# Spectra of q and k from one matmul each, and the patch stage's triple and double steps as single operations

## The chip, the cores and the metric

One core of a Trainium2 chip runs the whole program in one launch. The metric is device time in microseconds; the engines are TensorE (PE), VectorE (DVE), ScalarE (ACT), GpSimd (POOL) and SyncE (SP), whose queue issues all DMAs.

## The reference

Input x is 8 x 64 x 256 x 256, float32, and everything is computed in float32. A first block (1x1 convolution, three depthwise convolutions, channel and spatial attention, group norm) gives x1 = x + block0(x). The second block, which the change touches, works on the group-normalised x1:

```
hidden = einsum('bchw,oc->bohw', x, w_hidden)            # 64 -> 4 x 76 channels
hdw = depthwise 3x3 of hidden
q, k, v, v_value = split(hdw, 4, axis=1)                 # 76 channels each
qf, kf = rfft2(patch(q)), rfft2(patch(k))                # 8x8 patches: 40 complex frequencies
vf = replace_denormals(rfft2(patch(v)) * fft_param)
qk = replace_denormals(qf * kf);  qka, v_a = abs(qk), abs(vf)
qkp = phase(qf) - phase(kf);      v_p = phase(vf)
out1, out2, out3 = irfft2(v_a at qkp), irfft2(qka at v_p), irfft2(qka at qkp)
out_i = layernorm(out_i) over the 76 channels, weight and bias
return einsum(concat(v_value * out_i), w_proj)           # 228 -> 64 channels
```

`replace_denormals` puts 1e-10 where a real or imaginary part lies between -1e-10 and 1e-10.

## The kernel before, in words

The program loops over the 8 images. For each it runs the first block with the image resident in SBUF, stores x1 to DRAM, and then runs the patch stage: 128 steps of 512 pixels (8 rows by 64 columns, that is four groups of 128 pixels with two patches each). Every engine has its own program of the step, a function `layer1(m, s, g)`, and works on several steps at once: in turn m, TensorE convolves and transforms step m, and transposes and projects step m - 3; its inverse transform, and VectorE's deviations, belong to step m - 2; guard, cross products and norms to step m - 1. The engines meet by semaphores alone; within an engine the order of the calls in `layer1` is the order of the work. `bodies` writes out the first and last steps and loops over the middle in groups of eight.

TensorE, in turn m (L722): `conv` writes hdw of the four pixel groups into PSUM banks 0 to 3 (sixteen matmuls, and at its end four with half the rows, L676); `transpose_cat` (twelve, into banks 4, 0, 1); `idft` (three outputs, banks 5 to 7, a real and an imaginary matmul each, L650 and L651); `dft` (L688: six matmuls, real and imaginary of q, k and v, 80 rows each, 40 frequencies of two patches, into banks 2, 3, 0, 1, 2, 3); `project` (L718). A float32 matmul shows as two records. `dft` needs all four evacuations of hdw, `transpose_cat` needs `cat_done` and, for its second and third part, the first two evacuations, whose banks it takes over.

ScalarE (L925) takes the thresholds (L867, L870: what lies over the threshold, for the guard), the logarithm, exponential and square of the layer norm's variances (`rstds`), the normalising of the next rows (L850, in three steps of four), a copy of v_value, the squares of the guarded spectra (L885, L887), the four evacuations of the convolution (L860), those of the transposes (L916), the logs (L903), the squares of the deviations (L899, three), the evacuation of the four spectra of q and k (L923) and the root (L909).

VectorE (L1370) takes, in this order: `spectra` (L1276 to L1287), `residual1` (L1367), `normalised` (two Newton operations on 128 x 12 and three products, L1346 to L1356), `guard` (L1252: one operation for q and k, one for v), `crossed`, `norms`, in every second step one statistics operation of the next image (L1081), `deviations` (for each of the three outputs a sum over channels, L1331, and a subtraction, L1333), `log_sums`, `gated` (L1320, three), `variances` (L1338, and L1341 for the epsilon), `v_times_param` (L1297, two). GpSimd does nothing in the patch stage.

The setup runs once: SP issues 33 loads (L363), and TensorE's and VectorE's setup work waits for all of them.

## Time and profile before

| what | value |
|---|---|
| median of 3 runs | 27163.17 us (27160.27 to 27168.4) |
| profiled execution, its own time | 27167.3 us |
| its span | 27165.5 us |
| PE busy | 25201.5 us, 93% of the span |
| DVE busy | 24012.8 us, 88% |
| ACT busy | 18651.0 us, 69% |
| POOL busy | 1396.3 us, 5% |
| mean granted TensorE clock | 0.966 |

Busy is the time in which an engine has at least one instruction recorded. The records of TensorE overlap, so the sum of its durations is more than its busy time. The page shows the share of each engine over the span; the windows show it for a stretch; a list in order of time shows starts and durations and, in brackets, how long the engine was idle before and who ended that. A row of the windows gives the stretch, its length, the busy time of PE, PEld (weight loads), DVE, ACT and POOL with the number of instructions, the granted clock, the DMA engines' share and GB/s.

### The profile page before, as it was taken

Reading aid. Unit: us, or ns where it says so; the run is one execution under the profiler, and the core shown is the slowest. Engines: PE = TensorE matmul, PEld = TensorE weight load, DVE = VectorE, ACT = ScalarE, POOL = GpSimd, SP = SyncE. Lnnn points to the kernel's source line nnn. Section 1 sums busy time; section 2 is a strip of 40 time slices with the busy share of each in tenths; the row PEclk is TensorE's granted clock in tenths of the full one; section 3 lists DMA queues with packets and bytes.
Section 4 is the critical chain, followed back from the end, with each engine's and each line's share of the span. In section 5 each row is a group of like instructions: output and inputs, shape, how many; then the busy total and the mean of one; then the engine's idle time right before and its main releaser. Section 6 shows DMA issues by size and latency. Waiting matters only on the chain.

```text
span 27165.5 us, 392186 instructions
## 1 busy us (share of the span) xinstructions
PE 25201.5 (93%) x108858; PEld 15962.0 (59%) x108858; DVE 24012.8 (88%) x43712; ACT 18651.0 (69%) x32088; POOL 1396.3 (5%) x1028
## 2 busy tenths in 40 slices
PE   6799997999979999799997999979999799997999
PEld 2466644666446664566645666456664566645666
DVE  6799987999879998799987999879998799987999
ACT  3577766777667776677766777667776677766776
POOL 0100001000010001100011000110001100011000
PEclk9899998999989999899998999989999899998999
DMA  2222212222122221322213222132221322113221
GB/s 50 73 48 49 48 33 76 50 48 50 29 75 49 48 49 28 77 48 49 48 27 81 48 49 48 23 81 49 48 48 26 84 49 48 44 25 84 49 48 45
DMA packets 1187602, 1379.58 MB, mean 51 GB/s; under 512 B 52202, under 2 KB 1120342, under 8 KB 1120982
## 3 DMA queue, kind: packets, MB, share of 16 engines
q1 hardware_dynamic: 1187159, 1374.72, 21.4%
q8 instruction: 150, 2.46, 0.0%
q14 instruction: 293, 2.40, 0.0%
HBM read 1104.11 MB, written 270.34 MB: 51 GB/s over the span
## 4 chain that ended last, share of the span: by engine, by line
issue 84%; PE 10%; POOL 2%; SPq 1%; DMA 1%; ACT 1%; DVE 0%; POOLq 0%; ACTq 0%; DVEq 0%
PE psum L671 3%; POOL arena L967 2%; PE psum L688 1%; PE psum L672 1%; SPq L414 1%; PE psum L628 1%; PE psum L718 1%; PE psum L650 1%; PE psum L651 1%; PE psum L709 1%; DMA arena<-in_x 1%; SPq L423 1%; PE psum L676 1%; ACT arena L817 0%; POOL arena L976 0%
## 5 line engine op out<-in xcount | busy, mean ns | idle before, releaser
L671 PE MATMUL psum<-WA,arena 128*128 128x304 f32 x24576 | 7073.0, 424 | 239.8 <-ACT arena L850 239.8
L671 PEld LDWEIGHTS psum<-WA,arena 128*128 128x128 f32 x24576 | 4594.2, 190 | 2113.6 <-issue 628.8
L1156 DVE SCALAR_TENSOR_TENSOR arena<-arena,tap_w 128x512 f32<-128x512 f32 x4096 | 3094.9, 756 | 145.4
L850 ACT ACTIVATE arena<-arena,cols 64x2048 f32<-64x2048 f32 (+1 forms) x768 | 3072.5, 4002 | 158.3 <-DVE arena L1242 133.8
L885 ACT ACTIVATE arena<-arena 80x1216 f32<-80x1216 f32 x1024 | 1246.7, 1218 | 2232.9 <-DVE arena L1252 2232.5
L672 PE MATMUL psum<-WB,arena 128*128 128x304 f32 x8192 | 2766.1, 419 | 0.0
L899 ACT ACTIVATE arena<-arena 128x304 f32<-128x304 f32 x3072 | 1402.7, 457 | 1697.0 <-DVE arena L1333 1697.0
L1252 DVE SCALAR_TENSOR_TENSOR arena<-arena 80x1216 f32<-80x1216 f32 (+1 forms) x2048 | 2165.3, 1096 | 2.4 <-ACT arena L867 2.4
L688 PE MATMUL psum<-arena,FR 128*80 128x304 f32 x6144 | 2126.7, 427 | 16.3 <-ACT arena L860 15.1
L766 ACT ACTIVATE arena<-psum,cols 64x512 f32<-64x512 f32 (+1 forms) x3312 | 2078.2, 649 | 32.2
L650 PE MATMUL psum<-arena,GR 80*128 80x304 f32 x6144 | 2090.5, 422 | 0.0
L651 PE MATMUL psum<-arena,GI 80*128 80x304 f32 x6144 | 2084.0, 421 | 0.0
L688 PE MATMUL psum<-arena,FI 128*80 128x304 f32 x6144 | 2071.2, 419 | 0.0
L672 PEld LDWEIGHTS psum<-WB,arena 128*128 128x128 f32 x8192 | 1558.4, 190 | 540.9 <-issue 2.5
L1331 DVE TENSOR_REDUCE arena<-psum 128x4 f32<-128x304 f32 x3072 | 1446.2, 471 | 394.6 <-PE psum L651 319.8
L967 POOL TENSOR_TENSOR arena<-arena 128x512 f32<-128x512 f32 x512 | 651.9, 1273 | 21793.9 <-ACT arena L786 21793.9
L709 PE MATMUL psum<-consts,arena 128*128 128x128 f32 (+1 forms) x12288 | 1600.3, 281 | 158.9 <-DVE arena L1356 141.9
L718 PE MATMUL psum<-arena,WP 128*64 128x256 f32 (+1 forms) x12288 | 1722.5, 399 | 5.4 <-ACT arena L916 5.4
L571 PE MATMUL psum<-arena,K 128*128 128x512 f32 x3840 | 1710.2, 591 | 0.0
L709 PEld LDWEIGHTS psum<-consts,arena 128*128 128x128 f32 (+1 forms) x12288 | 1288.9, 130 | 609.2 <-issue 460.1
L916 ACT ACTIVATE arena<-psum 128x512 f32<-128x512 f32 (+1 forms) x3072 | 1590.1, 620 | 75.9 <-PE psum L709 75.9
L860 ACT ACTIVATE arena<-psum 128x304 f32<-128x304 f32 x4096 | 1403.7, 428 | 339.1 <-PE psum L676 338.5
(162 smaller groups left out, 42244.5 us busy)
## 6 DMA issues: line engine op xcount, KB each, us to landing
arena<-x_scratch SPq DMA_DIRECT2D x1016, 512.0 KB, 7.7
arena<-in_x SPq DMA_DIRECT2D x804, 512.0 KB, 6.4
x_scratch<-arena SPq DMA_DIRECT2D x256, 512.0 KB, 9.2
arena<-x_scratch SPq DMA_DIRECT2D x512, 256.0 KB, 3.9
out<-arena SPq DMA_DIRECT2D x512, 256.0 KB, 9.1
arena<-band_scratch SPq DMA_DIRECT2D x8, 1344.0 KB, 5.8
arena<-x_scratch SPq DMA_DIRECT2D x8, 448.0 KB, 4.7
band_scratch<-arena SPq DMA_DIRECT2D x1, 1344.0 KB, 4.8
```

Of the source, the lines that this page charges most:

```text
L571: mm(o, K5[:, 1, dx, :], near[:, above:above + 2, dx:dx + W], start=False, stop=False)
L650: mm(o, GR[:, :], z[:, 0, :], start=True, stop=False)
L651: mm(o, GI[:, :], z[:, 1, :], start=False, stop=True).then_inc(idft_done, 1)
L671: mm(o, pixels(q, slice(0, 128), 0, dx), WA[:, dx, :], start=(dx == 0), stop=False)
L672: mm(o, pixels(q, slice(0, 128), 1, 0), WB[:, 0, :], start=False, stop=False)
L688: mm(psum[0:NF2, dft_bank[k], 0:SBN], (FR, FI)[k % 2][:, :], hdw[:, t % 4, :, (k // 2) * E:(k // 2) * E + E], start=True, stop=True).then_ ...
L709: last = nc.tensor.transpose(psum[0:rows, cat_bank[k], 128 * q:128 * q + 128], cat[:, t % 2, q, 128 * k:128 * k + rows], ident)
L718: last = mm(psum[64 * h:64 * h + 64, proj_bank, 0:256], WP[0:rows, k, :], catT[0:rows, k, 256 * h:256 * h + 256], start=(k == 0), stop=(k ...
L766: i = fn(ring[64 * to:64 * to + 64, slot:slot + n, 2:2 + W], c1[half, r0_:r0_ + n, :], ACT.Silu, bias=b1[half])
L850: i = fn(ynorm[p0:p1, k, a, w0:w0 + W, :], xraw[p0:p1, a].rearrange("p r w -> p w r"), ACT.Identity, bias=shift[p0:p1], scale=cols[p0:p1, ...
L1156: i = v.scalar_tensor_tensor(o, rows, tap_w[:, k:k + 1], o, ALU.mult, ALU.add)
L1252: v.scalar_tensor_tensor(z, over[:, k0:k1, :].rearrange(flat), THR, z, ALU.subtract, ALU.min).then_inc(done, 1)
```

## The change

- The forward transform: one matmul of 128 columns (`FC`) gives the real and imaginary parts of q, one those of k; v keeps one real and one imaginary matmul. Real and imaginary parts share the 128 PSUM rows, since the transform of real data holds some frequencies twice (conjugates) and some have no imaginary part. The spectra get 108 rows (`NR`) in the order `ROWS`, in place of 80: 64 with both parts, four real ones, padding, and twelve mirrored ones. ScalarE evacuates each of the two banks with four copies (real, imaginary, and the two mirrored pieces).
- The banks of the transform are 0 to 3 in order, and none is used twice in a step.
- Guard, thresholds and squares: one operation each over v, q and k. `v_times_param`, the sums and subtractions of the layer norm, squares, gating and normalising: one operation each over all banks or all three outputs. All of a triple waits for the last of three inverse transforms.
- The epsilon and the Newton step (now three operations) of the layer norm move to GpSimd, each on 128 x 12.
- VectorE's order: guard ahead of `normalised`; `log_sums` ahead of `deviations`; `v_times_param` between `deviations` and `gated`. ScalarE's: the spectrum of q ahead of the squares of the deviations, that of k behind.
- Buffers: v's spectra and the cross products go from four to two.
- Setup: `GR`, `GI` and `param` are loaded by groups of rows (28 groups, three loads each, in place of four loads), and VectorE assembles `FR`, `FI` and `FC` by groups of columns (84 scalings in place of two).

The diff, cut, with less indentation:

```diff
+NR = 108
+MIR, SRC = 96, 32
+NIM = 64
+ROWS = []
+for a_ in range(2):
+    ROWS += [(0 + 2 * a_, a_, 0, 4, 2, 0), (64 + 2 * a_, a_, 0, 4, 2, 4),
+             (4 + 14 * a_, a_, 0, 1, 8, 1), (12 + 14 * a_, a_, 0, 1, 6, 2),
+             (44 + 10 * a_, a_, 6, 1, 2, 2), (46 + 10 * a_, a_, 0, 1, 8, 3),
+             (SRC + 6 * a_, a_, 1, 1, 3, 0), (SRC + 3 + 6 * a_, a_, 1, 1, 3, 4)]
+    ROWS += [(MIR + 6 * a_ + 3 * h_ + i_, a_, 7 - i_, 1, 1, 4 * h_) for h_ in range(2) for i_ in range(3)]
...
+        spectra_vqk = carve(NR, 2 * 6 * SBN).rearrange("p (k a n) -> p k a n", k=2, a=6)
+        vspec, spec = spectra_vqk[:, :, 0:2, :], spectra_vqk[:, :, 2:6, :]
+        over = carve(NR, 6 * SBN).rearrange("p (a n) -> p a n", a=6)
...
-        dft_bank = (2, 3, 0, 1, 2, 3)
+        dft_bank = (0, 1, 2, 3)
...
+        for row, a_, ky, step, n_, kx in ROWS:
+            loads.append((param[row:row + n_, :], rows_of(io["param"], ky, step, n_, kx)))
+            for dst, name in ((GR, "GR"), (GI, "GI")):
+                loads.append((dst[row:row + n_, :], rows_of(io[name][NF * a_:NF * a_ + NF], ky, step, n_, kx)))
...
         pe.wait_ge(outs_done, b * NSB + n + 1)
+        if t >= 1:
+            pe.wait_ge(dev_done, b * NSB + n)
         for j in range(3):
...
             o = psum[:, 5 + j, 0:SBN]
...
+            z = cross[:, t % 2] if j == 2 else outs[:, t % 2, 2 * j:2 * j + 2]
...
+                pe.wait_ge(vft_done, b * NSB + n)
...
-        for k in range(6):
...
-            if k >= 4:
-                pe.wait_ge(ft_done, b * EMPTIED + out_(n, t, k - 4) + 1)
-            mm(psum[0:NF2, dft_bank[k], 0:SBN], (FR, FI)[k % 2][:, :],
...
+        for k, (matrix, part) in enumerate(((FC, 0), (FC, 1), (FR, 2), (FI, 2))):
+            if k < 2 and t >= 3:
+                pe.wait_ge(ft_done, b * EMPTIED + tout(n, t, k + 1) + 1)
+            cols_ = 128 if k < 2 else NR
+            mm(psum[0:cols_, dft_bank[k], 0:SBN], matrix[:, :], hdw[:, t % 4, :, part * E:part * E + E],
                start=True, stop=True).then_inc(dft_done, 1)
...
     def thresholds(n, t):
...
+        act.wait_ge(ft_done, b * EMPTIED + out_(n, t, 1) + 1)
         if t >= 1:
             act.wait_ge(n2_done, b * NSB + n)
...
+        act.wait_ge(vft_done, b * NSB + n + 1)
+        fn(over[:, :, :], spectra_vqk[:, t % 2], ACT.Relu, bias=edge_col[0:NR],
+           scale=STEEP).then_inc(over_done, 1)
...
     def rstds(n, t):
...
+        act.wait_ge(veps_done, b * NSB + n + 1)
         if t >= 1:
...
+            act.wait_ge(lr_pool, b * 3 * NSB + 3 * n)
+        fn(lnst[:, 2, :], lnst[:, 1, :], ACT.Ln, scale=-2.0).then_inc(lr_act, 1)
...
     def spectrum_squares(n, t):
...
+        act.wait_ge(guard_done, b * NSB + n + 1)
+        fn(squares[:, :, :], spectra_vqk[:, t % 2], ACT.Square).then_inc(sq_done, 1)
...
     def deviation_squares(n, t):
-        for j in range(3):
...
-            fn(devsq[:, j], dev[:, t % 2, j], ACT.Square).then_inc(dsq_done, 1)
+        act.wait_ge(dev_done, b * NSB + n + 1)
+        if t >= 1:
+            act.wait_ge(var_done, b * NSB + n)
+        fn(devsq[:, :], dev[:, t % 2], ACT.Square).then_inc(dsq_done, 1)
...
+    def spectrum(n, t, c):
+        if t >= 2 and c == 0:
             act.wait_ge(prod_done, b * NSB + n - 1)
-        for c in range(4):
...
-            fn(spec[:, t % 2, c, :], psum[0:NF2, dft_bank[c], 0:SBN], ACT.Copy).then_inc(ft_done, 1)
+        act.wait_ge(dft_done, b * USES + use(n, t, c) + 1)
+        z = psum[:, dft_bank[c], 0:SBN]
+        re, im = spec[:, t % 2, 2 * c, :], spec[:, t % 2, 2 * c + 1, :]
+        fn(re[0:MIR], z[0:MIR], ACT.Copy)
+        fn(im[0:NIM], z[NIM:128], ACT.Copy, scale=has_im[NIM:128])
+        fn(re[MIR:NR], z[SRC:SRC + NR - MIR], ACT.Copy)
+        fn(im[MIR:NR], z[NIM + SRC:NIM + SRC + NR - MIR], ACT.Copy, scale=-1.0).then_inc(ft_done, 1)
...
             logs(m - 1, s - 1)
+        if s < NSB:
+            spectrum(m, s, 0)
         if old:
             deviation_squares(m - 2, s - 2)
         if s < NSB:
...
+            spectrum(m, s, 1)
         if new:
             roots(m - 1, s - 1)
...
+    def variance_eps(n, t):
+        if t >= 1:
+            pool.wait_ge(lr_pool, b * 3 * NSB + 3 * n)
+        pool.wait_ge(var_done, b * NSB + n + 1)
+        pool.sem_inc(pool_go, 1)
+        nc.gpsimd.tensor_scalar(lnst[:, 1, :], lnst[:, 0, :], -0.5 / E, -0.5e-5, ALU.mult,
+                                ALU.add).then_inc(veps_done, 1)
+    def newton(n, t):
+        if t >= 1:
+            pool.wait_ge(cat_done, b * NSB + n)
+        pool.wait_ge(lr_act, b * 3 * NSB + 3 * n + 3)
+        pool.sem_inc(pool_go, 1)
+        tt(lnst[:, 5, :], lnst[:, 4, :], lnst[:, 1, :], ALU.mult).then_inc(lr_pool, 1)
+        pool.wait_ge(lr_pool, b * 3 * NSB + 3 * n + 1)
+        pool.sem_inc(pool_go, 1)
+        nc.gpsimd.tensor_scalar(lnst[:, 5, :], lnst[:, 5, :], 1.5, None, ALU.add).then_inc(lr_pool, 1)
+        pool.wait_ge(lr_pool, b * 3 * NSB + 3 * n + 2)
+        pool.sem_inc(pool_go, 1)
+        tt(lnst[:, 7, :], lnst[:, 5, :], lnst[:, 3, :], ALU.mult).then_inc(lr_pool, 1)
+    def layer1(m, s, g):
+        if s >= 3:
+            newton(m - 3, s - 3)
+        if 2 <= s < NSB + 2:
+            variance_eps(m - 2, s - 2)
+    bodies(pool, layer1, NSB, 3, LBODY)
...
     def guard(n, t):
         flat = "p a n -> p (a n)"
-        for k0, k1, over_done, done in ((0, 4, over_qk, guard_qk), (4, 6, over_v, guard_v)):
...
+        dve.wait_ge(over_done, b * NSB + n + 1)
+        z = spectra_vqk[:, t % 2].rearrange(flat)
+        v.scalar_tensor_tensor(z, over.rearrange(flat), THR, z,
+                               ALU.subtract, ALU.min).then_inc(guard_done, 1)
...
     def v_times_param(n, t):
...
-        for c in (4, 5):
...
+        if t >= 2:
+            dve.wait_ge(outs_done, b * NSB + n - 1)
+        dve.wait_ge(dft_done, b * USES + use(n, t, 3) + 1)
+        two_banks = slice(dft_bank[2], dft_bank[3] + 1)
+        v.tensor_tensor(vspec[:, t % 2].rearrange("p a (b e) -> p (a b) e", e=E),
+                        psum[0:NR, two_banks, 0:SBN].rearrange("p a (b e) -> p a b e", e=E),
+                        param[:, :].unsqueeze(1).to_broadcast([NR, 2 * BLK, E]),
+                        ALU.mult).then_inc(vft_done, 1)
...
     def gated(n, t):
...
-        for j in range(3):
...
+        dve.wait_ge(dsq_done, b * NSB + n + 1)
+        v.tensor_tensor(dev[:, t % 2], dev[:, t % 2],
+                        hdw[:, t % 4, :, 3 * E:E4].unsqueeze(1).to_broadcast([128, 3, BLK, E]),
+                        ALU.mult).then_inc(vv_done, 1)
...
     def deviations(n, t):
         if t >= 2:
             dve.wait_ge(cat_done, b * NSB + n - 1)
-        for j in range(3):
...
+        dve.wait_ge(idft_done, b * 3 * NSB + 3 * n + 3)
+        o = psum[:, 5:8, 0:SBN].rearrange("p j (b e) -> p j b e", e=E)
+        sums = lnst[:, 6, :].rearrange("p (j b) -> p j b", j=3)
+        v.tensor_reduce(sums, o, AX.X, ALU.add).then_inc(sum_done, 1)
+        dve.wait_ge(sum_done, b * NSB + n + 1)
+        v.scalar_tensor_tensor(dev[:, t % 2], bc(sums, E), -1.0 / E, o,
+                               ALU.mult, ALU.add).then_inc(dev_done, 1)
     def variances(n, t):
...
+        dve.wait_ge(dsq_done, b * NSB + n + 1)
+        if t >= 1:
+            dve.wait_ge(veps_done, b * NSB + n)
         v.tensor_reduce(lnst[:, 0, :], devsq.rearrange("p j b e -> p (j b) e"), AX.X,
                         ALU.add).then_inc(var_done, 1)
...
-        v.tensor_scalar(lnst[:, 1, :], lnst[:, 0, :], 1.0 / E, 1e-5, ALU.mult,
...
     def normalised(n, t):
...
-        v.scalar_tensor_tensor(lnst[:, 5, :], lnst[:, 4, :], -0.5, lnst[:, 1, :],
-                               ALU.mult, ALU.mult).then_inc(lr_dve, 1)
...
-        v.scalar_tensor_tensor(lnst[:, 7, :], lnst[:, 5, :], 1.5, lnst[:, 3, :],
-                               ALU.add, ALU.mult).then_inc(lr_dve, 1)
...
+        dve.wait_ge(lr_pool, b * 3 * NSB + 3 * n + 3)
         dve.wait_ge(vv_done, b * NSB + n + 1)
         if t >= 2:
             dve.wait_ge(proj_done, b * NSB + n - 1)
-        for j in range(3):
...
+        v.tensor_tensor(cat[:, t % 2, :, 0:3 * E].rearrange("p b (j e) -> p j b e", j=3), dev[:, t % 2],
+                        bc(lnst[:, 7, :].rearrange("p (j b) -> p j b", j=3), E),
+                        ALU.mult).then_inc(cat_done, 1)
...
             residual1(m - 4, s - 4, (m - 4) // 8 + 1 if isinstance(m, int) else g + (s % LBODY >= 4))
+        if 1 <= s < NSB + 1:
+            guard(m - 1, s - 1)
         if 3 <= s < NSB + 3:
             normalised(m - 3, s - 3)
         if 1 <= s < NSB + 1:
-            guard(m - 1, s - 1)
             crossed(m - 1, s - 1)
             norms(m - 1, s - 1)
         if s < NSB and s % 2 == 0:
             chunk = m // 8 if isinstance(m, int) else g
             next_stats(chunk, s % 8 // 2, b * 512 + chunk * 32 + 544)
...
-            deviations(m - 2, s - 2)
         if 1 <= s < NSB + 1:
             log_sums(m - 1, s - 1)
         if 2 <= s < NSB + 2:
+            deviations(m - 2, s - 2)
+        if s < NSB:
+            v_times_param(m, s)
+        if 2 <= s < NSB + 2:
             gated(m - 2, s - 2)
             variances(m - 2, s - 2)
...
-            v_times_param(m, s)
...
```

## Rows read from the trace of the kernel before

**Rows 1.** Windows, patch stage of the first image: length, busy us (instructions), clock, DMA.

```profile
1500.00:3500.00 2000.00, 1999.99 (x9332) 1326.90 (x9331) 1879.19 (x3447) 1490.24 (x2625) 0.00 (x0) 1.00 0.21 49
```

**Rows 2.** In order of time, TensorE, one step: start, us, line, what, count.

```profile
2006.36 0.68 PE L650 MATMUL psum<-arena,GR 80*128 80x304 f32 x2
...
2009.43 0.68 PE L688 MATMUL psum<-arena,FR 128*80 128x304 f32 x2
...
2011.48 0.72 PE L688 MATMUL psum<-arena,FR 128*80 128x304 f32 x2
2012.04 0.68 PE L688 MATMUL psum<-arena,FI 128*80 128x304 f32 x2
2012.64 1.66 PE L718 MATMUL psum<-arena,WP 128*64 128x256 f32 x12
2014.24 1.80 PE L671 MATMUL psum<-WA,arena 128*128 128x304 f32 x6
...
2022.62 1.29 PE L676 MATMUL psum<-WB,arena 64*128 64x304 f32 x8
2023.85 1.53 PE L709 MATMUL psum<-consts,arena 128*128 128x128 f32 x12
2025.21 0.68 PE L650 MATMUL psum<-arena,GR 80*128 80x304 f32 x2
```

**Rows 3.** In order of time, VectorE, one step; idle time before it in brackets.

```profile
2020.07 2.12 DVE L1252 SCALAR_TENSOR_TENSOR arena<-arena 80x1216 f32<-80x1216 f32 x2
2022.11 1.41 DVE L1262 TENSOR_TENSOR arena<-arena 80x1216 f32<-80x1216 f32 x1
...
2024.34 1.10 DVE L1306 TENSOR_TENSOR arena<-arena 80x912 f32<-80x912 f32 x1
...
2026.44 0.47 DVE L1331 TENSOR_REDUCE arena<-psum 128x4 f32<-128x304 f32 x1 [0.50 <-PE psum L651]
...
2027.97 0.47 DVE L1333 SCALAR_TENSOR_TENSOR arena<-arena,psum 128x304 f32<-128x304 f32 x1
...
2029.99 1.25 DVE L1320 TENSOR_TENSOR arena<-arena 128x304 f32<-128x304 f32 x3
...
2033.40 0.78 DVE L1276 TENSOR_TENSOR arena<-arena 80x608 f32<-80x608 f32 x1
...
2037.37 0.16 DVE L1346 SCALAR_TENSOR_TENSOR arena<-arena 128x12 f32<-128x12 f32 x1
```

**Rows 4.** In order of time, ScalarE, the same step.

```profile
2021.52 1.22 ACT L885 ACTIVATE arena<-arena 80x1216 f32<-80x1216 f32 x1 [1.04 <-DVE arena L1252]
...
2023.57 1.37 ACT L860 ACTIVATE arena<-psum 128x304 f32<-128x304 f32 x4 [0.23 <-PE psum L676]
...
2028.47 0.46 ACT L899 ACTIVATE arena<-arena 128x304 f32<-128x304 f32 x1 [0.49 <-DVE arena L1333]
...
2029.86 1.33 ACT L923 ACTIVATE arena<-psum 80x304 f32<-80x304 f32 x4
...
2034.22 0.20 ACT L877 ACTIVATE arena<-arena 128x12 f32<-128x12 f32 x1
...
2034.81 4.01 ACT L850 ACTIVATE arena<-arena,cols 64x2048 f32<-64x2048 f32 x1
```

**Rows 5.** By line: GpSimd memset (mean ns); L988, L1221 (duration ns min/median/max).

```profile
L1455 POOL MEMSET const-float32-1.0<- 128x1 f32 x1 | 0.1, 99 | 0.0
...
L988 POOL TENSOR_TENSOR arena<-arena x256: 1259/1719/1837, 1046.0 to 24671.1; 128x512 f32 x96, 128x512 f32<-128x512 f32 x32
...
L1221 DVE TENSOR_TENSOR arena<-arena x256: 664/673/1801, 1045.3 to 24672.8; 128x512 f32<-128x512 f32 x64, 128x512 f32 x64
```

**Rows 6.** In order of time, the setup: SP's first and last loads, VectorE's 64-column scalings.

```profile
1.07 0.40 SPq L363 DMA_DIRECT2D consts<-in_consts  x1
...
17.51 1.12 SPq L363 DMA_DIRECT2D W<-in_w1T  x2
...
34.97 4.14 DVE L1021 TENSOR_SCALAR arena<-arena 128x64 f32<-128x64 f32 x25
```

More of the change, by code:

```diff
@@ L97, in build @@
         WB = sb("WB", [128, 2, E4])
-        param = sb("param", [NF2, E])
+        param = sb("param", [NR, E])
         WP = sb("WP", [128, 3, C])
-        FR = sb("FR", [128, NF2])
-        FI = sb("FI", [128, NF2])
-        GR = sb("GR", [NF2, 128])
-        GI = sb("GI", [NF2, 128])
+        FC = sb("FC", [128, 128])
+        FR = sb("FR", [128, NR])
+        FI = sb("FI", [128, NR])
+        GR = sb("GR", [NR, 128])
+        GI = sb("GI", [NR, 128])
         hring = work[:, 0:HR * 260].rearrange("p (r w) -> p r w", w=260)
@@ L343, in build @@
             (whT[0:64], io["whT"]), (whT[64:128], io["whT"]),
-            (param[0:NF, :], io["param"]), (param[NF:NF2, :], io["param"]),
             (wpr, io["wpT"]), (lnw, io["lnw"]), (lnb, io["lnb"]),
@@ L347, in build, with freqs, rows_of @@
         ]
+        def freqs(a):
+            return a.rearrange("(h y x) n -> x h y n", h=2, x=5)
+        def rows_of(a, ky, step, n, kx):
+            one = a.rearrange("(y x) n -> x y n", x=5)[kx]
+            return freqs(a)[kx, :, 0, :] if step == 4 else one[ky:ky + n]
+        for row, a_, ky, step, n_, kx in ROWS:
+            loads.append((param[row:row + n_, :], rows_of(io["param"], ky, step, n_, kx)))
+            for dst, name in ((GR, "GR"), (GI, "GI")):
+                loads.append((dst[row:row + n_, :], rows_of(io[name][NF * a_:NF * a_ + NF], ky, step, n_, kx)))
         packs = []
@@ L950, in layer1 @@
                     if s < NSB:
-                        spectrum(m, s)
+                        spectrum(m, s, 1)
                     if new:
@@ L997, in _ @@
             v.memset(caw1[:, :], 0.0)
+            for a in (GR, GI, param):
+                v.memset(a[:, :], 0.0)
+            for a in (FR, FI):
+                v.memset(a[:, :], 0.0)
+            v.memset(has_im, 1.0)
             v.memset(W1[:, :], 0.0).then_inc(memset_done, 1)
@@ L1003, in _ @@
             dve.wait_ge(memset_done, 2)
+            v.memset(cols[NIM:NIM + 4, 37:38], 0.0)
             dve.wait_ge(loaded, 16 * len(loads))
@@ L1062, in _, with frequencies @@
                                 wdb[64 * q:64 * q + 64, 8, :], ALU.mult)
-            for matrix, factor in ((FR, -SCALE), (FI, -SCALE), (GR, SCALE ** -2), (GI, SCALE ** -2)):
-                v.tensor_scalar(matrix[:, :], matrix[:, :], factor, None, ALU.mult)
+            for matrix in (GR, GI):
+                v.tensor_scalar(matrix[:, :], matrix[:, :], SCALE ** -2, None, ALU.mult)
+            def frequencies(dst, c0, src, a, ky, step, n, kx):
+                f = NF * a + 5 * ky + kx
+                v.tensor_scalar(dst[:, c0:c0 + n], src[:, f:f + 5 * step * (n - 1) + 1:5 * step], -SCALE, None, ALU.mult)
+            for row, a_, ky, step, n_, kx in ROWS:
+                frequencies(FR, row, fr_in, a_, ky, step, n_, kx)
+                frequencies(FI, row, fi_in, a_, ky, step, n_, kx)
+                if row < MIR:
+                    frequencies(FC, row, fr_in, a_, ky, step, n_, kx)
+                if 4 <= row < NIM:
+                    frequencies(FC, NIM + row, fi_in, a_, ky, step, n_, kx)
             for j in range(3):
@@ L1241, in _ @@
                     v.memset(ynorm[0:64, k, 1, W + 1:W + 2, :], 0.0)
-                    last = v.memset(ynorm[64:128, k, 1, W:W + 2, :], 0.0)
+                    v.memset(ynorm[64:128, k, 1, W:W + 2, :], 0.0)
+                    for c in (1, 3):
+                        last = v.memset(spec[NIM:MIR, k, c, :], 0.0)
                 last.then_inc(ln_ready, 1)
@@ L1274, in spectra @@
                     dve.wait_ge(root_done, b * NSB + n + 1)
-                    two = [NF2, 2, SBN]
-                    v.tensor_tensor(ratio[:, :, :], n2[:, k, 2:4, :], root[:, k, :].unsqueeze(1).to_broadcast(two),
+                    two = [NR, 2, SBN]
+                    v.tensor_tensor(ratio[:, :, :], n2[:, k, 0:4:3, :], root[:, k, :].unsqueeze(1).to_broadcast(two),
                                     ALU.mult).then_inc(ratio_done, 1)
@@ L1285, in spectra @@
                         dve.wait_ge(idft_done, b * 3 * NSB + 3 * n - 3)
[L1286 removed]
+                    for j, (factor, z) in enumerate(((-0.5 * SCALE, cross[:, t % 2]), (0.5, vspec[:, t % 2]))):
                         last = v.scalar_tensor_tensor(outs[:, k, 2 * j:2 * j + 2, :],
```

130 lines of the change are left out of this document (36 added, 94 removed).

## Prediction

> **What bounds the kernel now.** I read the page's engine shares first (TensorE 93%, VectorE 88%, ScalarE 69%, GpSimd 5%), then the windows, then the lists in order of time of one step. All parts of the change that repeat lie in the patch stage: 128 steps an image, 1024 in all. In 2000 us of that stage TensorE is busy for 1999.99, VectorE for 1879, ScalarE for 1490 and GpSimd for nothing, at a granted clock of 1.00, the 2.4 GHz level [rows 1]. A matmul's recorded duration overlaps the next one's, so "busy" proves little; the starts do. One step lasts from 2006.36 to 2025.21, that is 18.85 us, and its parts leave no hole: six inverse-transform matmuls 3.07 (0.51 each), six forward ones 3.21, projection 1.60, convolution 8.38, its last eight halves 1.23, twelve transposes 1.36 [rows 2]. TensorE is the bound, and 1024 x 18.85 = 19,300 us is 71% of the span.
>
> VectorE is close behind: in one step it waits only 0.50 us for TensorE, ahead of L1331 [rows 3]. So a microsecond taken from TensorE pays only if the loop through VectorE and ScalarE also gets shorter. That loop is the inverse transform, deviations, spectra, guard, ScalarE's squares, its evacuation of the convolution (L860, queued behind the squares), TensorE's transposes (they wait for that evacuation), and the next inverse transform.
>
> **TensorE's part.** Two of six forward matmuls go: 2 x 0.51 = 1.02 us. The old fifth one waited for a bank to be evacuated: it and its partner's first half take 0.56 instead of 0.51 [rows 2]; that wait is gone, 0.05. The new step by TensorE alone is 18.85 - 1.07 = 17.78 us. A weight matrix of 128 columns instead of 80 costs nothing while its load hides behind a matmul of 0.51, as the 128-column loads of the convolution do now.
>
> **VectorE's and ScalarE's part.** VectorE takes 0.47 us for 304 elements (three in 1.25, so 0.39 each back to back), 0.78 for 608, 1.10 for 912, 1.41 for 1216 [rows 3]: 0.31 more per 304, and of each operation 0.08 lies beside the next if that waits for nothing; if it does wait, some 0.03 is added. Partitions do not enter: 80 and 128 of them cost the same at 304. Hence 1824 elements take 2.05. ScalarE takes 0.46 for 304 and 1.22 for 1216 [rows 4], hence 0.97 for 912 and 1.73 for 1824; its four PSUM copies of 304 take 1.33 together.
>
> VectorE saves about 2.0 us a step: guard 0.14, v by param 0.16, deviations 0.62, gating 0.31, normalising 0.31, and the two small Newton operations and the epsilon one 0.16 each (L1346 [rows 3]). ScalarE gains four copies (1.2) and loses 0.3 in thresholds, 0.2 in squares, 0.4 in deviation squares.
>
> Now the new step, counted from the first forward matmul (t = 0). The deviations must now wait for all three inverse banks; today L1331 starts 0.21 after its bank's last slot [rows 2, 3], so t = 0.21. Reduce 1.10, subtract 1.10: done at 2.44. The product with param follows (its matmul is done by 2.3). ScalarE squares the 912 deviations from 2.47 to 3.44 (it starts 0.03 after VectorE's end [rows 3, 4]); gating starts at 3.47, variances at 4.49, spectra at 5.51. Spectra and residual take 3.97 as now (2033.40 to 2037.37), so the guard runs from 9.48 to 11.53 and the normalising ends at 12.55. Cross products take 2.23, norms 1.13 and 0.47: 16.30. ScalarE's logs (0.71) end at 17.04, the sum of logs at 17.46, and the next deviations can start at 17.78 + 0.21 = 17.99: 0.53 to spare. On every second step the statistics of the next image fill the wait for the logs.
>
> ScalarE after its deviation squares: second spectrum copies to 4.6, root to 5.0, thresholds to 6.7, three small ones of 0.20 to 7.4, row normalising (three steps of four) 4.01 to 11.2, a copy to 11.6, squares to 13.3. Evacuation could start at 13.07 by TensorE (0.95 after the last halves begin at 12.12 [rows 2, 4]) and starts at 13.25; its first two banks are out at 13.67 and 13.98, and TensorE wants them at 13.80 and 14.26. Transposes want the normalised tile at 13.35 and have it at 12.55. So without disturbance every wait is met, the closest by 0.13 us (the first bank), and the step is 17.78.
>
> **The new cost: four tiny operations on GpSimd**, one for the epsilon and three for Newton, each on 12 elements. The trace has no such one. Below is its memset of one element, 0.10 us; above is its shortest 512-element operation, 1.26 [rows 5]. I take 0.2, as 12 is near one. Their own time has room (roots of the variance end at 7.4, the result is wanted at 11.45). But they run beside VectorE, and the rows show what that does: the same addition of 512 elements on VectorE (L1221) takes 0.67 in the median and 1.80 at most, the one on GpSimd (L988) 1.26 at least and 1.84 at most [rows 5]. 1.80 is 0.67 plus nearly a whole GpSimd operation; 1.84 is 1.26 plus nearly a whole VectorE one. One stands still until the other is through.
>
> The Trainium skill states this as a rule ("SBUF — State Buffer", section "Who interferes with whom"): a VectorE instruction with two SBUF inputs and a GpSimd instruction that reads SBUF exclude each other for the whole instruction. The extremes of the rows agree with it. By that rule the three Newton operations, which fall into spectra and guard, would wait for one another's end up to the whole guard; that is my second rival.
>
> I charge VectorE 0.2 for the epsilon operation and 0.15 for the first Newton ones: 0.35 before the guard's end. Of that 0.13 is covered and about 0.20 is left. The third Newton operation runs behind the guard at worst, 0.3: normalising has 0.8 to spare, and the tail ends at 17.46 + 0.65 = 18.11, before the deviations of such a step can start (17.98 + 0.21). **Forecast: 17.98 us a step, 0.87 less, x 1024 = 891 us.**
>
> **Setup, once.** Loads go from 33 to 113 on SP's queue (28 row groups of three replace four). The 33 take from 1.07 to 18.63, 0.53 each [rows 6]; the setup matmuls wait for the last. 80 more: 42 us (32 to 45 at the first row's 0.40 and the last row's 0.56 each). VectorE gains 82 small scalings; 25 of 64 columns take 4.14 [rows 6], 0.17 each, fewer columns rather half: 7 (5 to 14). Together 49, bounds 37 to 59. Fills and drains of eight images I cost at nothing.
>
> **Sum.** The profiled execution took 27,167.3; 27,167.3 - 891 + 49 = 26,325. It stands 4 above the median of 27,163, so 26,320.
>
> **Rivals.**
> 1. *The small GpSimd operations disturb nothing* (they fall into VectorE's waits or beside operations with a PSUM input). Then 17.78: 27,163 - 1,096 + 49 = 26,116. For it: four operations of 0.2 in 17.8 us, and VectorE has waits at the gating and logs. Against: the epsilon operation is released just as the spectra begin, with no hole behind it.
> 2. *Newton comes out only behind the guard.* VectorE's back-to-back stretch (spectra, guard) keeps GpSimd out. Two or three of the chain then run after the guard, and normalising waits some 0.3 for each, 0.9: with the 0.35 above, normalising ends at 13.8 (TensorE wants 13.35), the tail at 18.7, against 17.99. The step is 18.5, the time 27,163 - 358 + 49 = 26,854. For it: GpSimd's median of 1.72 against 1.26 shows that it loses more often than VectorE [rows 5]. Against: the residual in between reads PSUM, and each dependent VectorE operation leaves a gap in which GpSimd can start.
> 3. *Slower than before: a small GpSimd operation has a large fixed price and holds VectorE for it.* Four of them in one loop; without them the loop is 17.63, so the gain is gone at 0.3 each. Halfway between the two ends, 0.68, gives 17.63 + 2.72 = 20.35, +1.50 a step: 27,163 + 1,536 + 49 = 28,750. At the top, 1.26, it would be 22.7. For it: nothing this small but a memset is in the trace. Against: 512 elements cost 1.26, which leaves little for a fixed part if elements cost anything.
> 4. *No change*, about 27,160: the merged steps, which wait for whole triples, cost as much overlap as they save. The walk above finds only 0.13 to spare, but 0.87 would have to be lost.
>
> **Numbers.** Forecast 0.50 (17.8 to 18.25: 26,140 to 26,600), rival 1 0.22, rival 2 0.20, rival 3 0.05, rival 4 0.03. The range takes rivals 1 and most of 2: 26,070 (17.75 with 37 of setup) to 26,780. Over 0.2% (54 us, about what a measurement of this kernel can tell from no change): faster 0.92, within 0.03, slower 0.05.
>
> **What would show it.** Right: four forward matmuls of 0.51 in a row, then projection; a step of 17.8 to 18.2 between two deviations; GpSimd operations of 0.1 to 0.3 in the patch stage, some stretched by a spectra operation or the guard; the first setup matmul some 40 us later. Wrong: VectorE waiting for GpSimd ahead of normalising (rival 2); VectorE spectra operations far above 0.78 (rival 3); holes between TensorE's transposes over 0.3 us, where evacuation comes late; ScalarE's partial copies above 0.3 each; merged VectorE operations well above 1.10 and 2.05.

## The result, and the profile after

| what | before | after |
|---|---|---|
| median, beside each other on one chip | 27163.08 us (27160.27 to 27168.4, 4 runs) | 26919.42 us (26917.76 to 26926.32, 4 runs) |
| ratio, 95% interval | | 0.9911 [0.9893, 0.9928] |
| span of the profiled execution | 27165.5 us | 26916.9 us |
| step, start to start of the variances' sum (8 x 127 intervals) | 18.848 us | 18.537 us |

The change makes the kernel faster, by 0.9% where 3.1% was forecast, and the time lies outside the forecast range. The span falls by 248.6 us: 1016 intervals x 0.311 give 316 back, setup and first block cost 33.4 more (first variance sum at 1252.5 instead of 1219.1), and the seven passages from one image's last variance sum to the next one's first cost 33 together. The forecast had 891 and 49.

The windows of the patch stage after (length, then busy time of PE, PEld, DVE, ACT and POOL, granted clock, DMA), the answer to [rows 1]:

```profile
1500.00:3500.00 2000.00, 1943.34 (x9067) 1320.11 (x9066) 1777.55 (x2104) 1687.39 (x2673) 438.87 (x431) 1.00 0.21 49
```

TensorE, which had no hole before, now stands still for 57 of 2000 us. ScalarE rose from 1490 to 1687. The granted clock is 1.00 as before, the 2.4 GHz level, so it has no part in this.

TensorE after, in order of time (start, duration, line; in brackets the idle time before and who ended it), the answer to [rows 2]:

```profile
2007.56 1.09 PE L739 MATMUL psum<-consts,arena 128*128 128x128 f32 x8 [0.76 <-ACT arena L890]
2008.49 0.68 PE L681 MATMUL psum<-arena,GR 108*128 108x304 f32 x2
...
2011.56 1.19 PE L719 MATMUL psum<-arena,FC 128*128 128x304 f32 x4
2012.59 0.68 PE L719 MATMUL psum<-arena,FR 128*108 128x304 f32 x2
2013.10 0.67 PE L719 MATMUL psum<-arena,FI 128*108 128x304 f32 x2
2013.70 1.66 PE L748 MATMUL psum<-arena,WP 128*64 128x256 f32 x12
2015.30 1.80 PE L702 MATMUL psum<-WA,arena 128*128 128x304 f32 x6
...
2024.90 1.81 PE L739 MATMUL psum<-consts,arena 128*128 128x128 f32 x12
2026.55 0.68 PE L681 MATMUL psum<-arena,GR 108*128 108x304 f32 x2
...
2029.62 0.68 PE L719 MATMUL psum<-arena,FC 128*128 128x304 f32 x2
...
2042.97 0.66 PE L739 MATMUL psum<-consts,arena 128*128 128x128 f32 x4
2044.30 1.09 PE L739 MATMUL psum<-consts,arena 128*128 128x128 f32 x8 [0.67 <-ACT arena L890]
```

The forward transform is what was predicted: four matmuls, from 2011.56 to 2013.70, 2.14 instead of 3.21. The new thing is the hole of 0.67 to 0.76 us in the transposes, which wait for ScalarE's evacuation of the convolution (L890, before L860). Two of the three turns normalise rows. In the one that doesn't, from 2011.56 to 2029.62, the wait is short: the twelve transposes at 2024.90 take 1.65 up to the next inverse transform instead of 1.36 [rows 2], and the step is 18.06.

The waits of the whole execution (engine and line, whom it waited for: us in total, times, longest) say how often:

```profile
PE psum L739 <- ACT arena L890: 477.4, 730, 1.2
...
DVE arena L1359 <- ACT arena L934: 196.2, 1008, 1.8
```

ScalarE after, in order of time, one step that normalises rows, from the forward matmul at 2029.62; the answer to [rows 4]:

```profile
2030.34 0.42 ACT L949 ACTIVATE arena<-psum 96x304 f32<-96x304 f32 x1 [1.26 <-PE psum L719]
2030.77 0.51 ACT L950 ACTIVATE arena<-psum,cols 64x304 f32<-64x304 f32 x1
2031.29 0.41 ACT L952 ACTIVATE arena<-psum 12x304 f32<-12x304 f32 x1
2031.72 0.42 ACT L953 ACTIVATE arena<-psum 12x304 f32<-12x304 f32 x1
2032.16 0.96 ACT L924 ACTIVATE arena<-arena 128x912 f32<-128x912 f32 x1
2033.15 0.42 ACT L949 ACTIVATE arena<-psum 96x304 f32<-96x304 f32 x1
...
2034.97 0.46 ACT L934 ACTIVATE arena<-arena 108x304 f32<-108x304 f32 x1
2035.33 1.80 ACT L898 ACTIVATE arena<-arena,cols 108x1824 f32<-108x1824 f32 x1
...
2037.79 4.04 ACT L880 ACTIVATE arena<-arena,cols 128x2048 f32<-128x2048 f32 x1
...
2042.08 1.71 ACT L913 ACTIVATE arena<-arena 108x1824 f32<-108x1824 f32 x1
2043.82 1.37 ACT L890 ACTIVATE arena<-psum 128x304 f32<-128x304 f32 x4
```

Read the starts of the copies: 30.34, 30.77, 31.29, 31.72, and the next instruction at 32.16. That is 0.43, 0.52, 0.43 and 0.44 from start to start, 1.82 for four. Before, four took 1.33 with the last one's tail [rows 4], 0.30 from start to start: each began 0.10 before its predecessor had ended. Now each begins 0.01 after. Nothing else in this chain is far from its price (L898 1.80 for 1.73, L880 4.04 for 4.01), but the second four start the root at 5.35 after the forward matmul instead of 4.6, and everything behind them is late by that much.

VectorE after, the same step, the answer to [rows 3]:

```profile
2029.83 1.11 DVE L1413 TENSOR_REDUCE arena<-psum 128x12 f32<-128x912 f32 x1 [0.24 <-PE psum L682]
2030.97 1.10 DVE L1415 SCALAR_TENSOR_TENSOR arena<-arena,psum 128x912 f32<-128x912 f32 x1
2031.99 0.78 DVE L1380 TENSOR_TENSOR arena<-psum,param 108x608 f32<-108x608 f32 x1
2033.15 1.11 DVE L1402 TENSOR_TENSOR arena<-arena 128x912 f32<-128x912 f32 x1 [0.38 <-ACT arena L924]
...
2035.46 0.79 DVE L1359 TENSOR_TENSOR arena<-arena 108x608 f32<-108x608 f32 x1 [0.18 <-ACT arena L934]
...
2039.38 2.05 DVE L1335 SCALAR_TENSOR_TENSOR arena<-arena 108x1824 f32<-108x1824 f32 x1
2041.53 1.11 DVE L1430 TENSOR_TENSOR arena<-arena 128x912 f32<-128x912 f32 x1
```

Every merged operation has the length it was priced at (1.10 and 2.05). The sums of deviations now start 0.21 after the forward matmul, as the walk said; the spectra wait 0.18 for the root, which comes late behind the copies.

GpSimd after, the step before that one, the answer to [rows 5]:

```profile
2017.41 0.84 POOL L1030 TENSOR_SCALAR arena<-arena 128x12 f32<-128x12 f32 x1 [12.74 <-DVE arena L1422]
2019.84 0.58 POOL L1039 TENSOR_TENSOR arena<-arena 128x12 f32<-128x12 f32 x1 [1.60 <-ACT arena L909]
2020.61 0.55 POOL L1042 TENSOR_SCALAR arena<-arena 128x12 f32<-128x12 f32 x1 [0.20 <-POOL arena L1039]
2021.34 2.09 POOL L1045 TENSOR_TENSOR arena<-arena 128x12 f32<-128x12 f32 x1 [0.18 <-POOL arena L1042]
```

These lengths are not the price of the operations: each of the four runs beside an operation of VectorE that reads two SBUF inputs, and ends 0.07 to 0.10 after it. The last one starts 0.02 after the guard (2021.32, 2.04 long) and ends 0.07 after it. At the end of the first image, where none of these VectorE operations runs beside them, the same four lines read:

```profile
3608.60 0.20 POOL L1030 TENSOR_SCALAR arena<-arena 128x12 f32<-128x12 f32 x1 [13.42 <-DVE arena L1422]
3610.08 0.21 POOL L1039 TENSOR_TENSOR arena<-arena 128x12 f32<-128x12 f32 x1 [1.28 <-ACT arena L909]
3610.49 0.24 POOL L1042 TENSOR_SCALAR arena<-arena 128x12 f32<-128x12 f32 x1 [0.20 <-POOL arena L1039]
3610.91 0.21 POOL L1045 TENSOR_TENSOR arena<-arena 128x12 f32<-128x12 f32 x1 [0.18 <-POOL arena L1042]
```

That is 0.20 to 0.24 each, the 0.2 that was taken.

### The profile page after: what moved, and what is told of

It is laid out like the page before. It is cut to its first block, busy times and chain, and to the rows that moved or that the text cites. A ratio compares the mean times of both kernels' runs of the same rounds, so it can differ in the third digit from the quotient of the medians.

```text
span 26916.9 us, 372091 instructions
## 1 busy us (share of the span) xinstructions
PE 24291.5 (90%) x104762; PEld 15660.7 (58%) x104762; DVE 22746.5 (85%) x30521; ACT 20295.8 (75%) x32088; POOL 5503.8 (20%) x5124
## 4 chain that ended last, share of the span: by engine, by line
issue 33%; PE 29%; ACT 29%; POOL 2%; SPq 2%; DVE 2%; ACTq 1%; DMA 1%; POOLq 0%; DVEq 0%
ACT arena L880 11%; PE psum L681 6%; PE psum L682 6%; PE psum L702 6%; PE psum L739 4%; PE psum L719 3%; ACT arena L950 3%; ACT arena L898 3%; ACT arena L953 2%; ACT arena L952 2%; POOL arena L999 2%; PE psum L703 2%; ACT arena L890 2%; PE psum L748 1%; ACT arena L913 1%
## 5 line engine op out<-in xcount | busy, mean ns | idle before, releaser
L1030 POOL TENSOR_SCALAR arena<-arena 128x12 f32<-128x12 f32 x1024 | 844.8, 825 | 13374.7 <-DVE arena L1422 13374.7
L880 ACT ACTIVATE arena<-arena,cols 64x2048 f32<-64x2048 f32 (+1 forms) x768 | 3094.7, 4031 | 168.7 <-DVE arena L1326 144.2
L913 ACT ACTIVATE arena<-arena 108x1824 f32<-108x1824 f32 x1024 | 1756.1, 1715 | 952.8 <-DVE arena L1335 952.8
L1045 POOL TENSOR_TENSOR arena<-arena 128x12 f32<-128x12 f32 x1024 | 2092.3, 2043 | 187.8 <-POOL arena L1042 187.8
L1335 DVE SCALAR_TENSOR_TENSOR arena<-arena 108x1824 f32<-108x1824 f32 x1024 | 2094.3, 2045 | 26.0 <-ACT arena L898 26.0
L949 ACT ACTIVATE arena<-psum 96x304 f32<-96x304 f32 x2048 | 860.2, 420 | 1659.3 <-PE psum L719 1633.9
L681 PE MATMUL psum<-arena,GR 108*128 108x304 f32 x6144 | 2087.7, 421 | 0.0
L682 PE MATMUL psum<-arena,GI 108*128 108x304 f32 x6144 | 2076.0, 419 | 0.0
L898 ACT ACTIVATE arena<-arena,cols 108x1824 f32<-108x1824 f32 x1024 | 1843.5, 1800 | 19.8 <-issue 18.9
L1413 DVE TENSOR_REDUCE arena<-psum 128x12 f32<-128x912 f32 x1024 | 1134.3, 1108 | 664.9 <-PE psum L682 659.7
L1370 DVE SCALAR_TENSOR_TENSOR arena<-arena 108x608 f32<-108x608 f32 x2048 | 1543.2, 795 | 53.4 <-DVE arena L1364 21.6
```

Source lines behind the costliest of these rows:

```text
L681: mm(o, GR[:, :], z[:, 0, :], start=True, stop=False)
L682: mm(o, GI[:, :], z[:, 1, :], start=False, stop=True).then_inc(idft_done, 1)
L880: i = fn(ynorm[p0:p1, k, a, w0:w0 + W, :], xraw[p0:p1, a].rearrange("p r w -> p w r"), ACT.Identity, bias=shift[p0:p1], scale=cols[p0:p1, ...
L898: fn(over[:, :, :], spectra_vqk[:, t % 2], ACT.Relu, bias=edge_col[0:NR], scale=STEEP).then_inc(over_done, 1)
L913: fn(squares[:, :, :], spectra_vqk[:, t % 2], ACT.Square).then_inc(sq_done, 1)
L1045: tt(lnst[:, 7, :], lnst[:, 5, :], lnst[:, 3, :], ALU.mult).then_inc(lr_pool, 1)
```

## The experiments

Theory A: the eight spectrum copies cost ScalarE 3.65 us a step instead of 2.43, because none overlaps the one before, and ScalarE's chain from the copies to the evacuation now sets the step; A1 within it says that the copies fail to overlap because their first partitions differ. Rival B: the GpSimd operations, or VectorE's wait for them, set the step. Rival C: the merged triples, which wait for the last of three, set it. Each step below is the mean of the 1016 intervals; each time is one run except where an interval is given, and the kernel before took 27,173 to 27,190 beside them.

**Without the mirror copies.**

```diff
-    fn(im[0:NIM], z[NIM:128], ACT.Copy, scale=has_im[NIM:128])
-    fn(re[MIR:NR], z[SRC:SRC + NR - MIR], ACT.Copy)
-    fn(im[MIR:NR], z[NIM + SRC:NIM + SRC + NR - MIR], ACT.Copy, scale=-1.0).then_inc(ft_done, 1)
+    fn(im[0:NIM], z[NIM:128], ACT.Copy, scale=has_im[NIM:128]).then_inc(ft_done, 1)
...
```

> The changed kernel without the two 12-row mirror copies of each of q and k on ScalarE (the twelve mirrored rows stay zero, so part of the spectrum is left out). Theory A (ScalarE's eight spectrum copies cost 0.44 us each where 0.30 was priced; in the three steps of four that normalise rows, ScalarE then reaches the convolution's evacuation 0.8 us late and TensorE's transposes wait): 1.7 us of ScalarE a step go, 0.85 of it behind the deviation squares; the steps with row normalising fall from 18.65 to about 17.95, the fourth from 18.15 to about 17.9; time about 26,300. Rival B (the small GpSimd operations, blocked by the guard, delay VectorE's normalising, and the triples that wait for the last of three inverse transforms): the copies lie beside that, the step stays at 18.5; time 26,900.

26,271.47 us, step 17.87, nearly all between 17.78 and 17.88. Four small copies are worth 0.67 us a step. GpSimd and the merged operations are all still there, so neither B nor C holds, by itself, the 0.56 us a step that the forecast missed. The shortest steps take 17.78, what the prediction gave TensorE alone.

**Eight copies, all from and to partition 0.**

```diff
-    fn(im[0:NIM], z[NIM:128], ACT.Copy, scale=has_im[NIM:128])
-    fn(re[MIR:NR], z[SRC:SRC + NR - MIR], ACT.Copy)
-    fn(im[MIR:NR], z[NIM + SRC:NIM + SRC + NR - MIR], ACT.Copy, scale=-1.0).then_inc(ft_done, 1)
+    fn(im[0:NIM], z[0:NIM], ACT.Copy, scale=has_im[0:NIM])
+    fn(spare[0:NR - MIR, 2 * c, :], z[0:NR - MIR], ACT.Copy)
+    fn(spare[0:NR - MIR, 2 * c + 1, :], z[0:NR - MIR], ACT.Copy, scale=-1.0).then_inc(ft_done, 1)
...
```

> The same eight copies on ScalarE, with the same numbers of rows and elements, but all of them read and write from partition 0 (the imaginary and mirrored pieces are then other rows, so the spectra of q and k are wrong). Theory A1 (a copy whose first partition differs from that of the copy before it does not overlap with it): the spacing falls from 0.43 to about 0.31, four copies from 1.83 to about 1.35, the step by 0.3 to 0.5; time 26,400 to 26,600. Rival A2 (a copy of fewer rows, or of another number of rows than the one before, costs 0.43 wherever it starts): spacing 0.43, time 26,900.

26,279.02 us, step 17.89. ScalarE in order of time in this kernel:

```profile
2007.65 0.40 ACT L950 ACTIVATE arena<-psum 96x304 f32<-96x304 f32 x1
2007.95 0.50 ACT L951 ACTIVATE arena<-psum,cols 64x304 f32<-64x304 f32 x1
2008.35 0.40 ACT L953 ACTIVATE arena<-psum 12x304 f32<-12x304 f32 x1
2008.65 0.40 ACT L954 ACTIVATE arena<-psum 12x304 f32<-12x304 f32 x1
2008.96 0.44 ACT L935 ACTIVATE arena<-arena 108x304 f32<-108x304 f32 x1
```

As many copies of as many elements, and each starts 0.10 before its predecessor's end again: 0.30, 0.40, 0.30, 0.31. So it is neither the number of copies nor their few rows; with equal first partitions the prediction's price of 0.30 holds, and the step is 0.09 below its 17.98. The time is below A1's range: the second four copies give back 0.51, and two more overlaps that A1 hadn't counted (the last section) 0.12 each, until TensorE's 17.78 is reached. The second copy, with a scale from a tile in place of none, is 0.1 longer in both kernels.

**Which side: the inputs' or the outputs' first partition.** First the copies read from partitions 0, 64, 32 and 96 but all write from 0:

```diff
-    fn(re[MIR:NR], z[SRC:SRC + NR - MIR], ACT.Copy)
-    fn(im[MIR:NR], z[NIM + SRC:NIM + SRC + NR - MIR], ACT.Copy, scale=-1.0).then_inc(ft_done, 1)
+    fn(spare[0:NR - MIR, 2 * c, :], z[SRC:SRC + NR - MIR], ACT.Copy)
+    fn(spare[0:NR - MIR, 2 * c + 1, :], z[NIM + SRC:NIM + SRC + NR - MIR], ACT.Copy, scale=-1.0).then_inc(ft_done, 1)
...
```

> The eight copies with their own input rows (from partitions 0, 64, 32, 96), but all written from partition 0 (the mirrored pieces go to a spare tile, so the mirrored rows of q and k stay zero). If a change of the input's first partition is what stops the overlap: spacing 0.43 as in the changed kernel, step 18.5, time 26,900. If that of the output's: 0.31 between all but none, step 17.9, time 26,280.

26,967.54 us, step 18.56: 0.43, 0.52 and 0.43 between the copies, as in the changed kernel. The last two of four, which differ in the input's first partition alone:

```profile
2015.80 0.41 ACT L953 ACTIVATE arena<-psum 12x304 f32<-12x304 f32 x1
2016.23 0.42 ACT L954 ACTIVATE arena<-psum 12x304 f32<-12x304 f32 x1
```

Then all read from 0 but write from 0, 64, 96 and 96:

```diff
-    fn(im[0:NIM], z[NIM:128], ACT.Copy, scale=has_im[NIM:128])
-    fn(re[MIR:NR], z[SRC:SRC + NR - MIR], ACT.Copy)
-    fn(im[MIR:NR], z[NIM + SRC:NIM + SRC + NR - MIR], ACT.Copy, scale=-1.0).then_inc(ft_done, 1)
+    fn(spare[NIM:128, c, :], z[0:NIM], ACT.Copy, scale=has_im[0:NIM])
+    fn(re[MIR:NR], z[0:NR - MIR], ACT.Copy)
+    fn(im[MIR:NR], z[0:NR - MIR], ACT.Copy, scale=-1.0).then_inc(ft_done, 1)
...
```

> The mirror image: all eight copies read from partition 0 and write from partitions 0, 64, 96, 96 (other rows, and the imaginary part goes to a spare tile, so the spectra are wrong). If a change of the output's first partition stops the overlap: spacing 0.43, except 0.31 between the last two, which start alike; step 18.4, time 26,800. If only the input's counts: 0.31, step 17.9, time 26,280.

26,501.34 us, step 18.14: the spacing is the expected one, the step 0.26 below the expected 18.4. The second four copies give back 0.15, and the same two overlaps as above 0.12 each. ScalarE in order of time in this second kernel:

```profile
2014.47 0.42 ACT L950 ACTIVATE arena<-psum 96x304 f32<-96x304 f32 x1 [1.30 <-PE psum L720]
2014.90 0.51 ACT L951 ACTIVATE arena<-psum,cols 64x304 f32<-64x304 f32 x1
2015.42 0.41 ACT L953 ACTIVATE arena<-psum 12x304 f32<-12x304 f32 x1
2015.74 0.40 ACT L954 ACTIVATE arena<-psum 12x304 f32<-12x304 f32 x1
```

0.43 and 0.52 where the output's first partition changes, 0.32 between the last two, which write from the same. In the first kernel the input's alone was enough, with 0.43 between the last two. So a change on either side loses the overlap.

**Newton and epsilon back on VectorE** (three small operations there, none on GpSimd).

```diff
-    dve.wait_ge(lr_pool, b * 3 * NSB + 3 * n + 3)
...
+    v.scalar_tensor_tensor(lnst[:, 5, :], lnst[:, 4, :], -0.5, lnst[:, 1, :], ALU.mult, ALU.mult).then_inc(lr_pool, 1)
...
+    v.scalar_tensor_tensor(lnst[:, 7, :], lnst[:, 5, :], 1.5, lnst[:, 3, :], ALU.add, ALU.mult).then_inc(lr_pool, 1)
...
```

> The changed kernel with the epsilon and Newton operations back on VectorE, GpSimd idle in this stage. Theory A: VectorE gets 0.5 us of work and some 0.3 of waits more; the steps with row normalising hide it (18.6 to 18.7), the fourth grows by 0.2 to 0.4; time 26,950 to 27,100. Rival B (what is lost is lost to GpSimd's operations, 0.55 to 2.09 us each): the step falls to about 18.1; time 26,450.

26,942.03 us, 8 below A's range; step 18.59, 0.06 more than with GpSimd. Rival B falls: it asked for 18.1, and without any GpSimd operation seven steps of eight are shorter by only 0.01 to 0.02. The eighth, at the turn of the loop, goes from 18.22 to 18.70.

**Row normalising in every step.** The same work, a quarter in each step instead of a third in three of four.

```diff
-    if s % SBROW >= 1 and s < NSB - SBROW:
+    if s < NSB - SBROW:
...
-        normalise_rows(row + 1, (s // SBROW + 1) % 2, s % SBROW - 1)
+        normalise_rows(row + 1, (s // SBROW + 1) % 2, s % SBROW, True)
...
```

> The changed kernel with the row normalising on ScalarE (4.05 us in three steps of four) spread evenly over four steps (about 3.05 each, same elements). Theory A: ScalarE reaches the evacuation 1 us earlier in the three steps, just after the guard's end lets it; all steps 18.05 to 18.2; time 26,400 to 26,550. Rival B: the mean load of ScalarE is the same, so is the mean step of 18.54; time 26,900.

26,554.03 us, 4 above the range; step 18.15, seven of eight 18.06 to 18.11, the one at the turn of the loop 18.22.

**The root ahead of the spectra.**

```diff
     logs(m - 1, s - 1)
+    roots(m - 1, s - 1)
 ...
-    roots(m - 1, s - 1)
```

> The changed kernel with ScalarE's root moved from behind the second spectrum to ahead of the first, where ScalarE stands idle for TensorE. Theory A: 0.36 us leave the stretch behind the deviation squares, so the evacuation comes 0.36 earlier in the steps with row normalising (18.65 to 18.3), and VectorE's spectra lose their 0.18 wait for the root (fourth step 18.15 to 17.95); time about 26,580. Rival C: the root, now ahead, waits for VectorE's sum of logs and holds the spectrum copies back by as much; time about 26,900.

26,675.61 us, some 100 more than A gave; step 18.29. The rival C of this expectation is another one than above, that the root would hold the copies back; it asked for 26,900. The row normalising still holds three steps of four, but the step without row normalising falls from 18.07 to 17.80. The 0.18 us that VectorE's spectra waited for the root (L934) are gone, and the merged triples are unchanged, so they don't hold that step either.

**Both, and the row loads not waited for by the first setup matmul.**

```diff
-    loads.append((param[row:row + n_, :], rows_of(io["param"], ky, step, n_, kx)))
+    late.append((param[row:row + n_, :], rows_of(io["param"], ky, step, n_, kx)))
...
+    dve.wait_ge(late_loaded, 16 * len(late))
```

> Root first, row normalising spread over four steps, and the 84 row loads of the setup waited for only where they are used. Theory A: with ScalarE on time in all steps the loop through guard and squares is left, without its 0.18 wait for the root: 17.85 to 17.95 a step, near TensorE's 17.78; setup some 25 us shorter; time 26,250 to 26,350. Rival: the loop through guard and squares stays at 18.07 for another reason; time 26,450.

26,266.04 us (26,256.11 to 26,273.57, 4 runs), ratio to the kernel before 0.9662 [0.9645, 0.9678]: faster than both kernels. The step is 17.87, seven of eight 17.80 to 17.86, so TensorE's 17.78 is nearly reached without any change to the copies, which follow each other as before (0.43, 0.52 and 0.43). The first variance sum is at 1228.0 instead of 1252.5: the loads' wait was 24.5 of the 33 us.

**What two parts are worth once ScalarE no longer holds the step.** On that version, Newton and epsilon back on VectorE, and then, apart, sums and subtractions of the layer norm per bank:

```diff
-    o = psum[:, 5:8, 0:SBN].rearrange("p j (b e) -> p j b e", e=E)
-    v.tensor_reduce(sums, o, AX.X, ALU.add).then_inc(sum_done, 1)
+    for j in range(3):
+        dve.wait_ge(idft_done, b * 3 * NSB + 3 * n + (j + 1))
+        o = psum[:, 5 + j, 0:SBN].rearrange("p (b e) -> p b e", e=E)
+        v.tensor_reduce(lnst[:, 6, 4 * j:4 * j + 4], o, AX.X, ALU.add).then_inc(sum_done, 1)
...
```

> The version with the early root and the spread row normalising (26,266 us, step 17.87, TensorE nearly alone on the path), with the epsilon addition and the Newton halves back on VectorE, so that GpSimd has no work in the steps. Theory A: with ScalarE no longer behind, VectorE's five or six small operations now lie ahead of the spectra in the guard loop, at some 0.1 us each, so that the step becomes 17.95 to 18.2 us and the time 26,350 to 26,650. Rival: VectorE has room for them and the move to GpSimd is worth no more than in the run of the changed kernel (0.05 us a step with the opposite sign there), so 26,240 to 26,330.

26,497.27 us, step 18.13: 17.97 in seven of eight instead of 17.80 to 17.86, and 18.78 at the loop's turn instead of 17.96. The move to GpSimd, worth 0.06 us a step in the changed kernel, is worth 0.26 here. The waits of TensorE's weight loads for the normalised tile, in the version without and with Newton on VectorE (the line numbers differ by its 24 fewer lines), say where:

```profile
PEld psum L743 <- DVE arena L1439: 211.9, 136, 9.3
```

```profile
PEld psum L743 <- DVE arena L1415: 653.6, 1016, 9.9
```

From 136 of 1024 steps it goes to nearly all.

> The same version with the layer norm's mirror sums and mean subtractions per bank again, three pairs instead of one merged pair. Theory A: six operations of about 0.51 us end later than the merged pair of 2.44 us by 0.5 us or so, TensorE waits for them at the forward transform, and the step becomes 18.1 to 18.3 us, the time 26,500 to 26,750. Rival: starting on the first bank while TensorE still fills the others hides it, the step stays at 17.87 and the time at 26,250 to 26,330.

26,350.97 us, step 17.98, between the two theories: 0.11 us a step. The six operations end 2.63 after the forward matmul begins, the merged pair 2.45. Starting on the first bank early hides most of it, not all.

## Why the prediction was wrong in size and right in sign

- **The step that failed: "ScalarE gains four copies (1.2)".** The spectrum copies went from 1.2 to 3.65 us a step, so ScalarE gained 2.4 and not 1.2: the four more came, and all eight lost their overlap. The price came from four copies with one first partition [rows 4]; the new ones read from 0, 64, 32 and 96 and write from 0, 0, 96 and 96. The trace of before already showed the other case, in rows that the prediction did not read: in the first block, ScalarE's copies between halves (L766) follow each other 0.01 us after the end where the first partition changes, and 0.10 before it where it doesn't. Two of them, 0.67 to 0.68 each, take 1.38 in the first case and 1.26 in the second:

```profile
307.93 1.38 ACT L766 ACTIVATE arena<-psum,cols 64x512 f32<-64x512 f32 x2
...
308.63 1.26 ACT L766 ACTIVATE arena<-psum,cols 64x512 f32<-64x512 f32 x2
```

- **Why that took half the gain.** The first four copies lie in the wait for the deviations, so their 0.6 us more cost 0.07. The second four lie in the chain to the evacuation, where the walk had 0.13 us to spare. By its own clock (t from the forward matmul) they end at 5.33 instead of 4.6, thresholds at 7.51 instead of 6.7, the row normalising at 12.21 instead of 11.2, and the evacuation starts at 14.20 instead of 13.25. Of these 0.95 us, 0.73 are there when the copies end; thresholds (0.07), the normalising (0.03) and small gaps bring the rest. Steps with row normalising take 18.65 in the mean; those without take 18.07, or 18.22 at the loop's turn, as the late root holds VectorE's spectra and with them the guard. The prediction named the loop and the sign to look for ("holes between TensorE's transposes over 0.3 us", "partial copies above 0.3 each"): both are what the trace shows. With ScalarE relieved (no mirror copies, or the early root and the spread rows) the step is 17.87, 0.11 under the forecast.
- **TensorE's part held.** 17.78 by TensorE alone; the shortest of the usual steps in the runs whose ScalarE is relieved take 17.78 to 17.80. The 128-column weight load cost nothing that shows: four forward matmuls take 2.14, two fewer by 1.07.
- **VectorE's lengths held**: 1.10 or 1.11 for 912 elements, 2.04 or 2.05 for 1824. The guard ends 11.81 after the forward matmul; 11.53 and the 0.35 charged for GpSimd make 11.88, but what fills it is the wait of 0.18 for the root and 0.07 from the late squares of the deviations, not GpSimd.
- **GpSimd's price held, its charge to VectorE didn't.** An operation takes 0.20 to 0.24 with nothing in its way. But the 0.35 charged to VectorE did not come: its operations kept their lengths (0.79 beside L1030, 2.04 beside L1045), and GpSimd alone waited, so that its last operation takes 2.09. Normalising starts 0.10 after the guard's end instead of 0.03. That is rival 2 in a mild form, with one operation behind the guard and not two or three; the tile is there at 13.02 and wanted at 13.35, so it cost nothing in this step. Rival 3 needed a large fixed price and a VectorE that is held for it; neither came.
- **Setup** came to 33, below the bounds of 37 to 59. The first setup matmul starts at 44.83 instead of 20.02, so the loads cost 25 and not 42: a load of one group of rows takes 0.25 and the next follows after 0.29, not 0.53 (SP in order of time in the changed kernel, near the last loads; the answer to [rows 6]):

```profile
43.29 0.25 SPq L394 DMA_DIRECT2D GR<-in_GR  x1
43.58 0.25 SPq L394 DMA_DIRECT2D GI<-in_GI  x1
```

- **Fills and drains**, costed at nothing, took 33 us over seven passages. A passage holds the next image's first block too, and in the run with Newton on VectorE the seven together took only 4 more than before; which wait grew wasn't traced, and the cause stays open.

The Trainium skill says of the shared port ("SBUF — State Buffer", section "Who interferes with whom") that the instruction that issues first has it and the other stands still for all of it. The trace agrees: the guard starts 0.02 before L1045, which takes 0.21 by itself and here ends 0.07 behind the guard.

## What to carry to other kernels

An operation's cost is the distance to the next start, and that depends on its neighbour as much as on its size: when a change cuts copies into pieces at other partitions, read rows of copies whose partitions change, and don't take the price of a run of equal ones. When the margin of a walk (0.13 us) is smaller than the uncertainty of one of its terms (four new copies), the case in which that wait is met late deserves a large chance. A duration beside another busy engine is not a price: look for a row in which the operation runs alone. A loop that was second becomes the bound at once when the first gets shorter: here spreading and reordering its work, with 24.5 us less of setup, took the ratio from 0.991 to 0.966.
